# A decoder layer on one core: weighing with a 64-column stationary operand, rows transposed a round later, and two of the first four casts of expert results by VectorE

## What was changed

Weighing takes both units of a pair in one stationary operand: 64 columns (two units of 32 query rows of one sequence) where there were 32, so 32 matmuls a pair in place of 48 (self-attention) and 64 (cross-attention); 16 of the 32 of a self-attention pair, those of the late keys, keep 32 columns. The copies of the probabilities are laid out for it. The projection moves to the lower half of its bank, and the normed rows are transposed early in the next even round, into the upper half of that bank, no more at the end of the odd round; ScalarE's copy of them moves with it, and the projection now waits for that copy. The casts of expert results 1 and 3 go from ScalarE to VectorE.

```diff
-        early_keysT = probsT_flat[:, 0:SW].rearrange("p (g l t) -> p g l t", g=GROUPS, l=2)
+        early_keysT = probsT_flat[:, 0:SW].rearrange("p (g b l s) -> p g b l s", g=GROUPS, b=PB, l=2)
-        pairT = probsT_flat.rearrange("p (n l t) -> p n l t", n=HP, l=2)
+        pairT = probsT_flat.rearrange("p (n b l s) -> p n b l s", n=HP, b=PB, l=2)
...
+        def turn_bank(t):
+
+            return dve_ps[:, 2 * P:4 * P] if t < UNITS - 1 else act_ps[:, 0:2 * P]
...
-        ROUTED = {14: (8,), 15: (9, 10, 11)}
+        ROUTED = {15: (8, 9, 10, 11)}
         VPART = NSEQ // 2
+        DVE_LEADS = (1, 3)
...
-                    nc.scalar.activation(yT[:, n, 2 * q * P:(2 * q + 2) * P], act_ps[:, 0:2 * P], ACT.Identity,
+                    nc.scalar.activation(yT[:, n, 2 * q * P:(2 * q + 2) * P], turn_bank(t), ACT.Identity,
...
+                    if t < UNITS and p >= 1:
+                        act.wait_ge(xnT_ready, p)
                     if p >= 1:
                         act.wait_ge(proj_ready, p)
-                    nc.scalar.copy(mixedT[:].rearrange("p l t -> p (l t)"), dve_ps[:, 0:2 * P]).then_inc(mixT_copied, 1)
+                    nc.scalar.copy(mixedT[:].rearrange("p l (b s) -> p l b s", b=PB),
+                                   dve_ps[:, 0:2 * P].rearrange("p (b l s) -> p l b s", l=2, s=HK)).then_inc(mixT_copied, 1)
...
             def leading(n):
+                if n in DVE_LEADS:
+                    return
...
                     pe.wait_ge(mixT_copied, p + 1)
+                    if t < UNITS and p >= 1:
+                        pe.wait_ge(yT_ready, p)
                     pe.wait_ge(w_in[p // LPAIRS, "o"], 16)
                     for l in range(2):
-                        mm = nc.tensor.matmul(dve_ps[:, (2 + l) * D:(3 + l) * D], mixedT[:, l, :], wqkvo[p // LPAIRS, "o"][:],
+                        mm = nc.tensor.matmul(dve_ps[:, l * D:(l + 1) * D], mixedT[:, l, :], wqkvo[p // LPAIRS, "o"][:],
...
                     pe.wait_ge(xn_ready, 2 * (p + 1))
-                    if t + 1 < UNITS:
-                        pe.wait_ge(q_used, t + 2)
...
-                        mm = nc.tensor.transpose(act_ps[:, l * P:(l + 1) * P], xn[:, l, :], ident[:])
+                        mm = nc.tensor.transpose(turn_bank(t)[:, l * P:(l + 1) * P], xn[:, l, :], ident[:])
...
+                def both(b):
+
+                    return slice(b % 2 * SEQ, (b % 2 + 1) * SEQ)
+
+                def late(b):
+
+                    return slice(b % 2 * SEQ + HK, (b % 2 + 1) * SEQ)
+
                 if a == 0:
                     for g in range(GROUPS):
+                        for first in range(0, PB, 2):
+                            for b in (first, first + 1):
+                                nc.tensor.matmul(o[both(b), b // 2 * GROUPS + g], early_keysT[:, g, b].rearrange("p l s -> p (l s)"),
+                                                 vals[:, PB * q + b, g], start=True, stop=False, skip_group_check=True)
+                            for b in (first, first + 1):
+                                mm = nc.tensor.matmul(o[late(b), b // 2 * GROUPS + g], late_keysT[:, g, rows(b)],
+                                                      vals[:, PB * q + b, GROUPS + g], start=False, stop=True, skip_group_check=True)
+                else:
+                    for hp in range(HP):
                         for b in range(PB):
-                            nc.tensor.matmul(o[rows(b), g], early_keysT[:, g, 0, rows(b)], vals[:, PB * q + b, g],
-                                             start=True, stop=True, skip_group_check=True)
-                    for g in range(GROUPS):
-                        for b in range(PB):
-                            nc.tensor.matmul(o[rows(b), GROUPS + g], early_keysT[:, g, 1, rows(b)], vals[:, PB * q + b, g],
-                                             start=True, stop=False, skip_group_check=True)
-                        for b in range(PB):
-                            mm = nc.tensor.matmul(o[rows(b), GROUPS + g], late_keysT[:, g, rows(b)],
-                                                  vals[:, PB * q + b, GROUPS + g], start=False, stop=True, skip_group_check=True)
-                else:
-                    for l in range(2):
-                        for hp in range(HP):
-                            for b in range(PB):
-                                mm = nc.tensor.matmul(o[rows(b), l * HP + hp], pairT[:, hp, l, rows(b)],
-                                                      vals[:, PB * q + b, hp, 0:PW], start=True, stop=True, skip_group_check=True)
+                            mm = nc.tensor.matmul(o[both(b), b // 2 * HP + hp], pairT[:, hp, b].rearrange("p l s -> p (l s)"),
+                                                  vals[:, PB * q + b, hp, 0:PW], start=True, stop=True, skip_group_check=True)
                 mm.then_inc(pv_ready, 1)
...
                 mix_transpose(t)
+                if t % 2 == 0:
+                    xn_transpose(t - 1)
...
-                if t < UNITS - 1:
-                    xn_transpose(t)
...
                 slot = n % (2 * FC)
+                if n in DVE_LEADS:
+                    dve.wait_ge(gelu_ready, n + 1)
+                    nc.vector.tensor_copy(h_hi[:, slot, :], h_raw[:, n % 4, :]).then_inc(h_hi_dve, 1)
+                    dve.wait_ge(h_hi_dve, DVE_LEADS.index(n) + 1)
+                else:
+                    dve.wait_ge(h_hi_ready, n + 1 - sum(i <= n for i in DVE_LEADS))
```

More of the change, by code:

```diff
@@ L218, in build_decoder_layer @@
             sem("w2_hi_ready"), sem("w2_lo_ready"), sem("h_hi_ready"), sem("h_lo_ready"))
+        h_hi_dve = sem("h_hi_dve")
         term_ready, accT_ready, accT_used = sem("term_ready"), sem("accT_ready"), sem("accT_used")
@@ L280, in turned @@
             return p if t % 2 == 1 and 0 <= p < PAIRS else None
-        def turned_count(t):
-            return max(0, (t - 4) // 2)
         def early_values(n, j, kh):
@@ L535, in probsT_copy @@
                         if a == 1:
-                            dst = pairT[:, half * 4:half * 4 + 4, l, :]
+                            dst = pairT[:, half * 4:half * 4 + 4, :, l, :]
                         else:
-                            dst = late_keysT if half else early_keysT[:, :, l, :]
-                        nc.scalar.copy(dst, probsT_ps[:, half, :].rearrange("p (n t) -> p n t", t=P)).then_inc(probsT_copied, 1)
+                            dst = late_keysT.rearrange("p g (b s) -> p g b s", b=PB) if half else early_keysT[:, :, :, l, :]
+                        nc.scalar.copy(dst, probsT_ps[:, half, :].rearrange("p (n b s) -> p n b s", n=GROUPS, b=PB)).then_inc(probsT_copied, 1)
             def side_stage(t):
@@ L583, in _ @@
                     mix_copy(t)
+                    if t % 2 == 0:
+                        yT_copy(t - 1)
                     side_stage(t)
@@ L598, in _ @@
                     exponentials(t)
-                    yT_copy(t)
                     probsT_copy(t)
@@ L870, in weigh @@
                 mm.then_inc(pv_ready, 1)
             def queries(t):
-                if turned_count(t) > 0:
-                    pe.wait_ge(yT_ready, turned_count(t))
                 if t == B1_ROUND + 1:
@@ L1098, in residual @@
                         dve.wait_ge(res_ready, q + 1)
-                    nc.vector.tensor_tensor(summed[:], dve_ps[:, 2 * D:4 * D].rearrange("p (l d) -> p l d", l=2),
+                    nc.vector.tensor_tensor(summed[:], dve_ps[:, 0:2 * D].rearrange("p (l d) -> p l d", l=2),
                                             res[:, n, 2 * q:2 * q + 2, :], ALU.add).then_inc(summed_ready, 1)
@@ L1232, in remainder @@
             def remainder(n):
-                dve.wait_ge(h_hi_ready, n + 1)
                 slot = n % (2 * FC)
+                if n in DVE_LEADS:
[4 more added lines that the diff above has]
+                    dve.wait_ge(h_hi_ready, n + 1 - sum(i <= n for i in DVE_LEADS))
                 nc.vector.tensor_tensor(h_lo[:, slot, :], h_raw[:, n % 4, :], h_hi[:, slot, :].bitcast(F32),
```

## What the kernel has to compute

```python
def _attn(q_in, k_in, v_in, wq, bq, wk, bk, wv, bv, wo, bo, causal):
    Q, Kp, V = (in @ w + b for each), reshaped to 16 heads
    scores = einsum('bqhd,bkhd->bhqk', Q, Kp) / sqrt(8)      # causal mask in self-attention
    o = einsum('bhqk,bkhd->bqhd', softmax(scores), V)
    return o @ wo + bo

x = layernorm(x + attn(x, x, x, ..., True), ln1)
x = layernorm(x + attn(x, ctx, ctx, ..., False), ln2)
# experts: E = 8, K = 2, FF = 512; gates are a softmax over the two best router weights
h  = gelu(einsum('td,edf->etf', x, w1) + b1)
eo = einsum('etf,efd->etd', h, w2) + b2
x = layernorm(x + einsum('etd,te->td', eo, combine), ln3)
```

## Where the time went without the edit

| | before |
|---|---|
| time, median of 3 (lowest, highest) | 188.27 us (187.97, 188.64) |
| the profiled execution, its own time | 189.86 us |
| span of its records | 188.1 us |
| busy: PE / PEld / DVE / ACT / POOL | 165.8 / 125.0 / 145.0 / 132.1 / 93.3 us |
| mean granted PE clock | 0.971 |
| PE records x66 of each of the three `up` products, mean | 404, 393, 395 ns |
| weighing, cross-attention (L868) | x512, 5.5 us busy |
| weighing, self-attention (L855, L859, L862) | 3 x128, 1.9 + 3.2 + 3.1 us busy |

### Profiler output for the unedited kernel

The page is one execution under the profiler, slowest core; times in us unless marked ns, Lnnn a source line. Parts: engine busy times, 40 slices in busy tenths (PEclk is TensorE's granted clock), DMA queues, the critical chain, the costliest instruction groups (busy, mean ns, idle before and its releaser), DMA issues.

```text
span 188.1 us, 5314 instructions
## 1 busy us (share of the span) xinstructions
PE 165.8 (88%) x2038; PEld 125.0 (66%) x2038; DVE 145.0 (77%) x288; ACT 132.1 (70%) x245; POOL 93.3 (50%) x126
## 2 busy tenths in 40 slices
PE   7998987999889799589999999967999999999810
PEld 2755654667556558578788878845888888888800
DVE  5886784678795867636997999799969998666890
ACT  3549775678869697668798958648897888889000
POOL 6499985595988545767449859910001100000020
PEclk9999997899999999969999999999999999999995
DMA  4464451403240300031305800000084010000001
GB/s 104 115 185 116 116 152 30 125 21 78 80 119 27 88 3 3 3 83 32 112 5 190 261 0 0 0 0 3 17 281 153 0 48 12 0 0 0 2 0 56
DMA packets 16312, 12.33 MB, mean 66 GB/s; under 512 B 2920, under 2 KB 12944, under 8 KB 16288
## 3 DMA queue, kind: packets, MB, share of 16 engines
q1 hardware_dynamic: 14672, 11.28, 20.4%
q10 hardware_dynamic: 1616, 0.72, 1.4%
HBM read 10.91 MB, written 0.56 MB: 61 GB/s over the span
## 4 chain that ended last, share of the span: by engine, by line
PE 60%; DVE 17%; issue 8%; POOL 7%; ACT 4%; DMA 1%; DVEq 0%; ACTq 0%; POOLq 0%
PE probsT_ps L984 12%; PE scores_ps L785 6%; PE scores_ps L963 6%; PE scores_ps L962 6%; PE scores_ps L961 6%; PE dve_ps L984 4%; PE probsT_ps L899 4%; DVE h_lo L1236 3%; POOL r_buf L1532 3%; POOL xn L1509 3%; PE dve_ps L868 2%; DVE probsT L1248 2%; DVE probsT L1251 2%; PE dve_ps L809 2%; PE scores_ps L682 2%
## 5 line engine op out<-in xcount | busy, mean ns | idle before, releaser
L624 ACT ACTIVATE probs<-scores_ps,bias_cols 128x512 f32<-128x512 f32 x64 | 44.1, 694 | 14.8 <-PE scores_ps L963 12.9
L1236 DVE TENSOR_TENSOR h_lo<-probs,h_hi 128x512 fp32r<-128x512 f32 x64 | 44.1, 727 | 12.1 <-ACT h_hi L616 11.9
L616 ACT CAST h_hi<-probs 128x512 fp32r<-128x512 f32 x64 | 38.0, 622 | 0.0
L1549 POOL TENSOR_TENSOR rstd<-ve,neg_half 128x2 f32<-128x2 f32 (+1 forms) x3 | 2.8, 925 | 56.7 <-DVE ve L1275 56.7
L961 PE MATMUL scores_ps<-y2T_hi,w_hi 128*128 128x512 f32 (+1 forms) x66 | 26.6, 404 | 0.0
L963 PE MATMUL scores_ps<-y2T_hi,w_lo 128*128 128x512 f32 (+1 forms) x66 | 26.1, 395 | 0.0
L962 PE MATMUL scores_ps<-y2T_lo,w_hi 128*128 128x512 f32 (+1 forms) x66 | 26.0, 393 | 0.0
L1118 DVE TENSOR_REDUCE top<-scores_ps 128x16 f32<-128x1024 f32 (+1 forms) x16 | 17.4, 1087 | 10.1 <-PE scores_ps L785 8.4
L984 PE MATMUL probsT_ps<-h_hi,w_hi 128*128 128x512 f32 (+1 forms) x48 | 18.5, 385 | 2.2 <-DVE h_lo L1236 2.2
L984 PE MATMUL probsT_ps<-h_lo,w_hi 128*128 128x512 f32 (+1 forms) x48 | 18.0, 375 | 0.0
L984 PE MATMUL probsT_ps<-h_hi,w_lo 128*128 128x512 f32 (+1 forms) x48 | 17.9, 374 | 0.0
(11 more groups left out here) (177 smaller groups left out, 342.7 us busy)
## 6 DMA issues: line engine op xcount, KB each, us to landing
vals<-gates_dram SPq DMA_DIRECT2D x16, 256.0 KB, 5.1
raw_sb<-in_L_xattn_e_w SPq DMA_DIRECT2D x8, 256.0 KB, 3.0
x_sb<-in_L_xattn_e_w SPq DMA_DIRECT2D x8, 256.0 KB, 2.8
res<-in_x SPq DMA_DIRECT2D x8, 64.0 KB
ctx_sb<-in_ctx ACTq DMA_DIRECT2D x2, 256.0 KB, 6.5
spread<-keysT SPq DMA_DIRECT2D x32, 16.0 KB
out<-x_sb SPq DMA_DIRECT2D x8, 64.0 KB
x_sb<-in_x SPq DMA_DIRECT2D x1, 256.0 KB, 3.3
```

Of the source, the lines that this page charges most:

```text
L616: nc.scalar.copy(h_hi[:, n % (2 * FC), :], h_raw[:, n % 4, :]).then_inc(h_hi_ready, 1)
L624: nc.scalar.activation(h_raw[:, n % 4, :], up_bank(n), ACT.Gelu, bias=bias_cols[:, i:i + 1]).then_inc(gelu_ready, 1)
L1236: nc.vector.tensor_tensor(h_lo[:, slot, :], h_raw[:, n % 4, :], h_hi[:, slot, :].bitcast(F32), ALU.subtract).then_inc(h_lo_ready, 1)
```

## On the chip

The edit cost 3.3% of the run time.

| | before | after |
|---|---|---|
| time, median (lowest, highest) | 188.12 us (186.38, 188.64; 4 runs) | 193.95 us (193.49, 194.43; 4 runs) |
| ratio after / before | | 1.0327, 95% interval 1.0252 to 1.0402 |
| profiled execution, own time / span | 189.86 / 188.1 us | 193.52 / 191.8 us |
| busy PE / DVE / ACT | 165.8 / 145.0 / 132.1 us | 175.7 / 146.6 / 130.0 us |
| PE instructions in the records | 2038 | 1654 |

The kernel is slower by 5.8 us. The profiled execution of before took 1.7 us more than its median, so the two spans differ by 3.7 us only. PE has 384 instructions less and is busy 9.9 us more.

A forecast was written before the change was run, and what follows sets the result against it. The prediction took PE to set the pace where the change acts. Weighing +3.6, pauses -3.9, normed rows -1.5, clock -1.3 and casts zero summed to -3.1 us: likeliest 185.2 us, range 182.5 to 189.0 us.

The forecast's parts named there:

- The weighing of a self-attention pair costs as much more as that of a cross-attention pair, 0.45 us: In PE's weighing, self-attention pairs were taken like cross-attention pairs: 0.45 us more in each of 8 pairs, +3.6 us.
- 64 columns run at 27 ns a record: In PE's cross-attention weighing, 64 wider instructions at 27 ns each, between 20 and 36, take 1.7 us a pair.
- The pauses inside the weighing shrink from 5.4 to 1.5 us: PE's unexplained pauses in the densest instruction bursts of the weighing shrink as those hold fewer instructions, -3.9 us.
- The rows transposed a round later save 1.5 us of PE's wait: In the rounds, later transposition of the normed rows leaves GpSimd time to finish: -1.5 of 1.9 us of wait.
- Half of the low clock behind the pauses returns, 1.3 us: PE's low clock behind two pauses costs about 1.0 and 1.6 us; half of it should return, -1.3 us.
- The casts on VectorE are worth nothing: The two casts moved to VectorE are priced at zero, since PE has no idle time from 82 to 94 us.
- The forecast's way to a slower kernel: Weighing at 36 ns, +8.2 us; half the pauses gone, -2.7 us; rows -1.5 us: 192.3 us; chance of slower 0.17.

## Afterwards

### Why the prediction was wrong

It forecast 185.2 us, a gain of 3.1 us; the kernel takes 193.95 us, 5.8 us more than before. The main cause is one thing that the sum had no term for: in the self-attention the weighing now alternates between matmuls with 64 and with 32 stationary columns, two and two, and each change of width costs PE 0.125 us. There are 15 changes in each of its four pairs (a pair is two units of query rows that are weighed together), 15 x 0.125 x 4 = 7.5 us. With the same matmuls in two blocks of one width each the kernel took 187.21 us in place of 193.95; with blocks of four, 189.65 us; a pair took 1.70, 2.45 and 3.45 us with 1, 7 and 15 changes. (In these two orders late queries lose part of what the early keys give to their sums; the instructions are the same.)

The Trainium skill, "TensorEngine Tiling (Array Packing)", section Key Properties, says that changing the tiling mode, not just the tile, drains TensorE. The runs agree with the rule, at 0.125 us a change here. They show that the time goes with the number of changes, not that a drain is what takes it.

The steps one by one:

- **The weighing of a self-attention pair costs as much more as that of a cross-attention pair, 0.45 us.** This is the step that failed. The self-attention pair went from 0.97 to 3.45 us, +2.5 us, 9.9 us in all where 1.8 were forecast; without the 7.5 us of the changes it is 2.4 us. Half of its 32 matmuls keep 32 columns, and the diff shows them between the wide ones; the forecast counted instructions and never asked what the order does. No row of the trace before showed such an alternation inside the weighing. With the self-attention alone put back to 32 columns the kernel took 187.98 us, no loss against before.
- **64 columns run at 27 ns a record (a float32 matmul is two records), between 20 and 36.** The cross-attention ran at 31 ns: +0.77 us a pair for the forecast 0.45, 3.1 us in all, inside the bounds. A place here is the group of result rows, 64 or 32 of the 128, that one weighing matmul writes. The paces fit places that work side by side: 32 columns held to two places ran at 20 ns a record, in four at 10. Two places of 64 columns now stand where four of 32 did, and each of the two still takes 32 records a pair, at about 62 ns each where they took about 38 (9.4 x 4) with 32 columns. So the halved instruction count halves no place's work.
- **The pauses inside the weighing shrink from 5.4 to 1.5 us.** Right in kind, and the gain was larger: the kernel after has none left, nor had any variant of it with the wide matmuls in both attentions, but for one of 0.3 us. With 32 columns and the rest of the change they were 8.0 us, and with 32 columns in the self-attention alone 3.7 us.
- **The rows transposed a round later save 1.5 us of PE's wait.** The wait (1.9 us) did go. It goes with the later place and the 32-column weighing of before, and it goes as well with the 64-column weighing alone (193.29 us), where a slower PE gives GpSimd the time anyway; so beside the wide weighing the later place has nothing left to save. With the 32-column weighing put back, the other parts made the kernel 1.4% slower than before (190.98 us), with 2.6 us more of pauses.
- **Half of the low clock behind the pauses returns, 1.3 us.** About right in size, in part by luck: all of the 3.4 us of low clock before 94 us went with the pauses, and about (1 - 0.95) x 10 + (1 - 0.80) x 6 = 1.7 us of it came back at a place that the forecast did not name, from 120 to 136 us, behind a wait of 2.0 us for the remainders that VectorE computes in the expert steps.
- **The casts on VectorE are worth nothing.** Not tried alone; they take 0.47 us each there, and with all else of the change they cost about 0.7 us by the medians, within the spread (193.95 against 193.29 us without them and without the later transposition).

The forecast's way to a slower kernel ended at 192.3 us, near the result, but it got there by wide matmuls at 36 ns a record and by half of the pauses remaining; neither happened.

### What to carry to other kernels

Count what each column place of the array has to do, not the instructions: a stationary operand twice as wide in half as many places leaves each place as many records, and longer ones (62 ns for 38 here). Where matmuls of two widths must be mixed, put all of one width together where the sums allow it (here every order tried with fewer changes loses part of the sums); each change cost 0.125 us, as much as a dozen of the narrow records. And a pause that no engine explains, at the densest burst of short instructions, is a real term: with the same work in fewer and slower instructions the pauses (5.4 us before) were gone, and with 32 columns in the self-attention, making the cross-attention's matmuls wide gained about 2.6 us although its weighing took 3.1 us more.

### What the runs showed of the hardware

- A change between 64 and 32 stationary columns (128 rows) cost PE 0.125 us, the same whether 7, 13 or 15 of them lay in a pair (2.45, 3.20, 3.45 us against 1.70 us with one).
- The moving side does not set the pace of these short matmuls: at 64 columns 18 moving columns took 31 ns a record, 36 took 33; at 32 columns in four places 18 took 9.4 ns and 36 took 10. At 32 columns in two places only, 36 moving columns took 20 ns.
- Pauses of PE without a releaser (1.0 to 2.8 us) came only in kernels that weigh with records of 10 ns, seven of the nine inside such a burst and two a record behind one, and with different lengths: 5.4 us in the kernel before, 8.0 us and 3.7 us with 32 columns in both attentions and in the self-attention alone. The kernel with 3.7 us of pauses also spread more (186.9 to 189.3 us in ten runs) than one without (186.9 to 188.0 us in ten runs with two blocks of one width).
- All nine pauses end 1.2 to 1.6 us after a 16 KB packet of DMA queue q8, whose kind is "instruction", has landed; in the kernel before, one packet lasts from 27.23 to 28.19 us, and PE is idle until 29.41 us. The queue moved 16 such packets for the 2038 records of before and 13 for the 1654 of after, one for 127 records; a cross-attention burst of 128 records takes 1.20 us, and these packets took 0.9 to 1.4 us each. This points to a PE that has used up its instructions and waits for more. No run changed that alone, so it is not shown. The end of that pause, and the row of the queue on the pages before and after:

```profile
29.41 0.23 PE L859 MATMUL dve_ps<-vals,probsT 128*32 128x36 f32 x3 [2.09 <-issue]
```
```profile
q8 instruction: 16, 0.26, 0.6%
```
```profile
q8 instruction: 13, 0.21, 0.4%
```
